# Eight-core linear attention and routed FFN: attention pairs, output projection, transposed loads and router sums re-ordered

### Which function is being tuned?

```python
def _L0_attn_ref(x, Wq, bq, Wk, bk, Wv, bv, Wproj, bproj, wq_feat, wk_feat):   # H=16, DH=64, F=256
    ...
    q_prime = jnp.exp(jnp.einsum('bnhd,df->bnhf', q, wq_feat))
    k_prime = jnp.exp(jnp.einsum('bnhd,df->bnhf', k, wk_feat))
    k_sum = k_prime.sum(axis=1)
    D_inv = 1.0 / (jnp.einsum('bnhf,bhf->bnh', q_prime, k_sum) + 1e-06)
    context = jnp.einsum('bnhf,bnhd->bhfd', k_prime, v)
    out = jnp.einsum('bnhf,bhfd,bnh->bnhd', q_prime, context, D_inv)
    return out.reshape(b, n, H * DH) @ Wproj + bproj

def _L0_ffn_ref(x, Wr, br, W1, b1, W2, b2):                                     # 8 experts, DFF=4096
    top1 = jnp.argmax(jnp.einsum('bh,he->be', x.mean(axis=1), Wr) + br, axis=-1)
    h = jax.nn.relu(jnp.einsum('bnh,bhf->bnf', x, W1[top1]) + b1[top1][:, None, :])
    return jnp.einsum('bnf,bfh->bnh', h, W2[top1]) + b2[top1][:, None, :]

x = x + _L0_attn_ref(_layernorm(x), ...)
x = x + _L0_ffn_ref(_layernorm(x), ...)
```

### Which lines change?

- The two attention batches of slot 1 of each query step T = 36 to 63 are issued apart, in slots 1 and 3; VectorE takes the second half of a tile's statistics ahead of its first eviction of the query product instead of behind it.
- No projection starts at T = 64 by itself: projection 28 is spread over T = 64 and 65, beside the last features, and 29, 30 and 31 follow at T = 66, 67 and 68. Tiles 30 and 31 get transposed-attention buffers of their own.
- The first transposed loads of y are issued at T = 63, and the others are placed ahead of the last transposes of attention; x1 and y stores of the last four tiles come behind all of these.
- The router takes tiles 30 and 31 from x1 (after the residual) with rstd as the moving operand, plus a product with nmr, instead of from the normalized rows of tile 31; GpSimd sums tiles 0 to 29.
- ScalarE's and VectorE's programs of the last steps are written out in the matching order.

```diff
+    attT += [bvw(16384 + 4096 * i, 128, 2048).rearrange("p (c t) -> p c t", t=256)
+             for i in range(2)]
...
-    FEAT_Q, ATT_Q = (0, 5, 8, 13), (1, 5, 10, 13)
+    FEAT_Q, ATT_Q = (0, 5, 8, 13), ((1, 0), (3, 0), (5, 1), (5, 1), (10, 2), (10, 2), (13, 3), (13, 3))
...
-    FEAT_E, ATT_E = (0, 4, 8, 12), (1, 5, 9, 13)
+    FEAT_E, ATT_E = (0, 4, 8, 12), tuple((k, k // 4) for k in (1, 1, 5, 5, 9, 9, 13, 13))
+    PLAN_S = [{0: (r, 0, 4), 4: (r, 4, 8), 8: (r + 1, 0, 4), 12: (r + 1, 4, 8)} for r in (0, 2)]
...
-    LDY = {0: ((0, 0), (0, 1)), 1: ((0, 2),), 2: ((0, 3), (1, 0)), 3: ((1, 1), (1, 2)),
-           4: ((1, 3),)}
...
+    def att_buf(u):
+        return attT[u % 2 + (2 if u >= NH - 2 else 0)]
+
+    def out_tile(T):
+        return T - 36 if T < 2 * NG + NH else max(T - 37, NH - 4)
...
         ldxq(0)
-        for T in range(2 * NG, T_END + 1):
+        for T in range(2 * NG, 2 * NG + NH):
...
-            if T == 2 * NG + NH:
-
+            if T == 2 * NG + NH - 1:
                 sp.wait_ge(s_c[0][3], 2 * NG + NH)
                 for b in range(2):
                     sp.wait_ge(s_yst[b], 16 * 4)
-            for k, r in LDY.get(T - 2 * NG - NH, ()):
-                ldy(k, r)
-            if 0 <= T - 36 < NH:
+                ldy(0, 0)
+            if 0 <= T - 37:
+                y_store(T - 37)
+            if T == 2 * NG + NH - 1:
+                ldy(0, 1)
+            if 0 <= T - 36:
                 x1_store(T - 36)
+        tpa(NH - 3)
+        ldxB(NH - 2)
+        for k, r in ((0, 2), (0, 3), (1, 0)):
+            ldy(k, r)
+        tpa(NH - 2)
+        ldy(1, 1)
+        ldy(1, 2)
+        ldxB(NH - 1)
+        tpa(NH - 1)
+        y_store(NH - 5)
+        ldy(1, 3)
+        for u in range(NH - 4, NH):
+            x1_store(u)
+            y_store(u)
...
                 if norm:
                     residual(u - 1, 3)
-                chain_kq(T, 0, 2)
                 if norm:
                     stats_y(u - 1, 1)
+                chain_kq(T, 0, 2)
                 taken(m - 1)
...
-        pe.wait_ge(s_ysum, 2 * (NH - 1))
+        pe.wait_ge(s_ysum, 2 * (NH - 2))
         pe.wait_ge(s_ms, 5)
         for c in range(8):
-            i_r = pe.matmul(PF[0][:, c:c + 1], ysum[:, c * 128:(c + 1) * 128], onesf[:, 0:1],
-                            start=(c == 0), stop=False, skip_group_check=True)
-
-        for t in range(2):
-            pe.wait_ge(s_ap[1], 2 * (NH - 1) + t + 1)
-            for c in range(8):
-                i_r = pe.matmul(PF[0][:, c:c + 1],
-                                xn[1][:, t * D + c * 128:t * D + c * 128 + 128], onesb[:, :],
-                                start=False, stop=(t == 1), skip_group_check=True)
+            pe.matmul(PF[0][:, c:c + 1], ysum[:, c * 128:(c + 1) * 128], onesf[:, 0:1],
+                      start=(c == 0), stop=False, skip_group_check=True)
+        for u in (NH - 2, NH - 1):
+            pe.wait_ge(s_res, 4 * u + 4)
+            pe.wait_ge(s_rs, NH + u + 1)
+            for t in range(2):
+                for c in range(8):
+                    pe.matmul(PF[0][:, c:c + 1],
+                              xB[u % 4][:, t * D + c * 128:t * D + c * 128 + 128],
+                              rstd[u % 2][:, t:t + 1], start=False, stop=False,
+                              skip_group_check=True)
+            pe.wait_ge(s_nm, NH + u + 1)
+            for t in range(2):
+                i_r = pe.matmul(PF[0][:, 0:8], onesf[:, :],
+                                nmr[u % 2][:, t:t + 1].to_broadcast([128, 8]), start=False,
+                                stop=(u == NH - 1 and t == 1), skip_group_check=True)
```

More of the change, by code:

```diff
@@ L81, in build_program @@
     b1sel = sb("b1sel", [128, 32], F32)
-    onesb = sb("onesb", [128, 1], BF16)
     idxw = sb("idxw", [128, 1], I32)
@@ L399, in tpa @@
             sp.wait_ge(s_qt, 4 * (u + 1))
-            if u >= 2:
+            if 2 <= u < NH - 2:
                 sp.wait_ge(s_pj, 4 * (u - 1))
-            sp.dma_start_transpose(out=attT[u % 2].rearrange("p c (t k) -> p (c t) k", k=128),
+            sp.dma_start_transpose(out=att_buf(u).rearrange("p c (t k) -> p (c t) k", k=128),
                                    in_=attk[u % 2]).then_inc(s_ta[u % 2], 16)
@@ L423, in sp_prog @@
         ldxq(0)
-        for T in range(2 * NG, T_END + 1):
+        for T in range(2 * NG, 2 * NG + NH):
             if T % 2 == 0 and (T - 30) // 2 < NG:
                 ldxq((T - 30) // 2)
-            if 0 <= T - 35 < NH:
+            if 0 <= T - 35:
                 tpa(T - 35)
-            if 0 <= T - 34 < NH:
+            if 0 <= T - 34:
                 ldxB(T - 34)
@@ L433, in sp_prog @@
                 sp.dma_start(out=wrc, in_=wrc_d[:, :]).then_inc(s_wr, 16)
-            if 0 <= T - 37 < NH:
-                y_store(T - 37)
-            if T == 2 * NG + NH:
+            if T == 2 * NG + NH - 1:
                 sp.wait_ge(s_c[0][3], 2 * NG + NH)
@@ L592, in norm_y @@
                 act.wait_ge(s_yst[L % 2], 16 * ((L - NH) // 2))
-                act.wait_ge(s_ysum, 2 * (L - NH - 1))
+                act.wait_ge(s_ysum, 2 * min(L - NH - 1, NH - 2))
             if q == 0 and L < NH + 2:
@@ L613, in act_prog @@
                     ln_rstd(T + 4)
-        for T in range(2 * NG + 4, T_END + 1):
+        for T in range(2 * NG + 4, 2 * NG + NH):
             f = 8 * (T - 2)
-            feats, unit = T < 2 * NG + 2 + NH, T < 2 * NG + NH
             L = NH + T - 37
             norm = L >= NH
[L619 to L639, removed]
-                ln_rstd(L)
[L641 to L653, removed]
+            exp(f)
+            snap_ab(T, 0, 1)
+            exp(f + 1)
+            snap_ab(T, 0, 6)
+            snap_ab(T, 0, 7)
+            exp(f + 2)
+            exp(f + 3)
+            if norm:
+                ln_rstd(L)
+            exp(f + 4)
+            exp(f + 5)
+            if norm:
+                for q in range(4):
+                    norm_y(L, q)
+            exp(f + 6)
+            exp(f + 7)
+        for T in range(2 * NG + NH, 2 * NG + NH + 2):
+            for i in range(8):
+                exp(8 * (T - 2) + i)
+                if T == 2 * NG + NH and i == 3:
+                    ln_rstd(2 * NH - 5)
+        for L in range(2 * NH - 5, 2 * NH - 2):
+            if L > 2 * NH - 5:
+                ln_rstd(L)
+            for q in range(4):
+                norm_y(L, q)
+        ln_rstd(2 * NH - 2)
+        ln_rstd(2 * NH - 1)
+        for L in range(2 * NH - 2, 2 * NH):
+            for q in range(4):
+                norm_y(L, q)
         for b in range(2):
@@ L906, in dve_prog @@
         ln_nmr(1)
-        dve.memset(onesb[:, :], 1.0)
         for b in range(2):
@@ L976, in stats_y @@
             aggr(NH + u, t)
-        for T in range(2 * NG + 2, T_END + 1):
+        for T in range(2 * NG + 2, 2 * NG + NH):
             m = 4 * (T - 2)
             u = T - 36
-            unit, proj, norm = T < 2 * NG + NH, 0 <= u < NH, u >= 1
+            proj, norm = u >= 0, u >= 1
             if u < 0:
@@ L990, in dve_prog @@
                 taken(m + 2)
-            elif unit:
+            else:
                 if norm:
                     residual(u - 1, 3)
-                chain_kq(T, 0, 2)
                 if norm:
                     stats_y(u - 1, 1)
+                chain_kq(T, 0, 2)
                 taken(m - 1)
@@ L1011, in dve_prog @@
                 taken(m + 2)
[L1012 to L1026, removed]
+        u = NH - 5
+        m = 4 * (2 * NG + NH - 2)
+        residual(u, 3)
+        taken(m - 1)
+        stats_y(u, 1)
+        residual(u + 1, 0)
+        taken(m)
+        taken(m + 1)
+        ln_nmr(NH + u)
+        residual(u + 1, 1)
+        taken(m + 2)
+        taken(m + 3)
+        residual(u + 1, 2)
+        taken(m + 4)
+        stats_y(u + 1, 0)
+        taken(m + 5)
+        residual(u + 1, 3)
+        taken(m + 6)
+        taken(m + 7)
+        residual(u + 2, 0)
+        residual(u + 2, 1)
+        stats_y(u + 1, 1)
+        residual(u + 2, 2)
+        residual(u + 2, 3)
+        ln_nmr(NH + u + 1)
+        stats_y(u + 2, 0)
+        residual(u + 3, 0)
+        residual(u + 3, 1)
+        stats_y(u + 2, 1)
+        residual(u + 3, 2)
+        residual(u + 3, 3)
+        ln_nmr(NH + u + 2)
+        stats_y(u + 3, 0)
+        residual(u + 4, 0)
+        stats_y(u + 3, 1)
+        residual(u + 4, 1)
+        ln_nmr(NH + u + 3)
+        stats_y(u + 4, 0)
+        residual(u + 4, 2)
+        dve.wait_ge(s_res, 4 * NH - 1)
+        bn(2 * NH - 1, xB[(u + 4) % 4], 2)
+        residual(u + 4, 3)
+        dve.wait_ge(s_res, 4 * NH)
+        bn(2 * NH - 1, xB[(u + 4) % 4], 3)
+        aggr(2 * NH - 1, 1)
+        ln_nmr(2 * NH - 1)
         def y_combine(k, step):
@@ L1430, in outproj @@
                 i_p = pe.matmul(CO[half],
-                                attT[u % 2][:, dc, t * 128:(t + 1) * 128],
+                                att_buf(u)[:, dc, t * 128:(t + 1) * 128],
```

(32 more changed lines are left out.)

### What did one profiled run look like?

The page is one execution under the profiler, slowest core; times in us unless marked ns, Lnnn a source line. Parts: engine busy times, 40 slices in busy tenths (PEclk is TensorE's granted clock), DMA queues, the critical chain, the costliest instruction groups (busy, mean ns, idle before and its releaser), DMA issues.

```text
span 2764.8 us, 55444 instructions; the slowest of 8 cores (2756.3 to 2764.8 us)
## 1 busy us (share of the span) xinstructions
PE 2652.3 (96%) x18597; PEld 1431.7 (52%) x18850; DVE 1552.1 (56%) x3099; ACT 1145.7 (41%) x1605; POOL 551.7 (20%) x306
## 2 busy tenths in 40 slices
PE   3999999989999999879999999999999999999999
PEld 2666666666666666434444444444444444444444
DVE  5766666566777777755555545555643333333343
ACT  2677777776767667634444444444300000000000
POOL 2111111013454455521000000000022222211221
PEclk9999999999999999989999999999999999999999
DMA  9656565467887887886454244355955555555553
GB/s 200 190 156 153 155 155 154 109 133 205 226 226 224 230 230 217 211 180 144 122 137 115 92 115 122 98 128 128 228 166 163 171 177 183 183 175 172 160 170 131
DMA packets 349650, 458.51 MB, mean 166 GB/s; under 512 B 210352, under 2 KB 282304, under 8 KB 337088
## 3 DMA queue, kind: packets, MB, share of 16 engines
q1 hardware_dynamic: 327568, 395.41, 50.8%
q0 software_dynamic: 12592, 25.97, 6.5%
q10 hardware_dynamic: 9216, 33.56, 3.0%
HBM read 249.64 MB, written 180.36 MB: 156 GB/s over the span
## 4 chain that ended last, share of the span: by engine, by line
PE 93%; issue 2%; DVE 2%; DMA 2%; SPq 1%; ACT 1%; DVEq 0%; ACTq 0%; POOL 0%; POOLq 0%
PE pc L1411 12%; PE pc L1492 12%; PE pa L1492 10%; PE pc L1430 8%; PE pc L1537 6%; PE pf L1547 6%; PE pa L1537 6%; PE pf L1492 6%; PE pc L1547 6%; PE pc L1403 5%; PE pa L1547 4%; PE pf L1268 2%; PE pf L1314 2%; PE pa L1335 2%; PE pa L1292 2%; PE pa L1411 2%
## 5 line engine op out<-in xcount | busy, mean ns | idle before, releaser
L557 ACT ACTIVATE arena<-pf 128x1024 bf16<-128x1024 f32 x512 | 503.3, 1022 | 171.2 <-PE pf L1314 97.3
L1411 PE MATMUL pc<-arena 128*128 128x256 bf16 x3072 | 379.7, 274 | 36.9 <-DMA arena<-arena 33.2
L1492 PE MATMUL pc<-arena 128*128 128x512 bf16 x1507 | 381.4, 380 | 11.4 <-DMA arena<-w,idxh 9.7
L1411 PEld LDWEIGHTS pc<-arena 128*128 128x128 bf16 x3072 | 283.1, 98 | 97.8 <-issue 67.2
L1492 PE MATMUL pa<-arena 128*128 128x512 bf16 x1252 | 315.6, 380 | 2.7 <-ACT arena L685 1.0
L1710 POOL TENSOR_TENSOR arena<-arena,ctxT 128x1024 f32<-128x1024 f32 x64 | 150.2, 2368 | 602.6 <-DMA arena<-x1scr 592.4
L1492 PEld LDWEIGHTS pc<-arena 128*128 128x128 bf16 x1536 | 150.2, 98 | 192.1 <-issue 11.8
L1430 PE MATMUL pc<-arena 128*128 128x512 bf16 x962 | 232.6, 384 | 15.9 <-DMA arena<-arena 5.9
L1104 DVE SCALAR_TENSOR_TENSOR arena<-pf,arena 128x512 bf16<-128x512 f32 x192 | 132.7, 691 | 161.7 <-ACT arena L685 81.0
L1492 PEld LDWEIGHTS pa<-arena 128*128 128x128 bf16 x1280 | 125.3, 98 | 153.3 <-issue 3.3
L1492 PE MATMUL pf<-arena 128*128 128x512 bf16 x753 | 195.0, 379 | 0.8
(11 more groups left out here) (127 smaller groups left out, 3396.6 us busy)
## 6 DMA issues: line engine op xcount, KB each, us to landing
arena<-x SPq DMA_DIRECT2D x64, 1024.0 KB, 6.8
hscr<-arena SPq DMA_DIRECT2D x128, 512.0 KB, 3.3
arena<-hscr SPq DMA_DIRECT2D x64, 1024.0 KB, 7.9
x1scr<-arena SPq DMA_DIRECT2D x32, 1024.0 KB, 5.2
out<-arena ACTq DMA_DIRECT2D x64, 512.0 KB, 7.8
arena<-x1scr SPq DMA_DIRECT2D x31, 1024.0 KB, 12.4
xqscr<-arena SPq DMA_DIRECT2D x16, 1792.0 KB, 8.6
arena<-xqscr SPq DMA_DIRECT2D x16, 1792.0 KB, 11.6
```

What stands on the lines that cost most here:

```text
L557: act.activation(qk[f % 4], PF[f % 2][:, :], AF.Exp).then_inc(s_exp, 1)
L1411: i_m = pe.matmul(bank[:, jj * 256:(jj + 1) * 256], wt[:, dc, c:c + 128], xt[:, dc, :], start=(first and dc == 0 and jj == 0), stop=(dc == ...
L1492: i_m = pe.matmul(bank, wt[:, dc, :], mv[:, dc, :], start=(first and dc == 0), stop=(dc == 3), skip_group_check=True)
```

### How long did it take before?

| what | value |
|---|---|
| time, median of 3 runs | 2766.45 us (2765.17 to 2869.32) |
| the profiled execution's own time | 2766.39 us |
| its span (slowest core) | 2764.8 us |
| PE busy | 2652.3 us (96%) |
| VectorE busy | 1552.1 us (56%) |
| ScalarE busy | 1145.7 us (41%) |
| GpSimd busy | 551.7 us (20%) |
| chain that ended last | PE 93%, issue 2%, DVE 2%, DMA 2%, SPq 1%, ACT 1% |

### What happened to the run time?

The kernel now needs 0.63% more time.

| | before | after |
|---|---|---|
| time, median of 7 runs, us | 2766.7 | 2786.07 |
| ratio to before, 95% interval | | 1.0063 [1.0050, 1.0076] |
| profiled execution's own time, us | 2766.39 | 2783.18 |
| span of its slowest core, us | 2764.8 | 2781.6 |

The kernel became slower by 0.63%, about 17 us. The ratios leave out the executions in which one die showed a lower clock and the medians count them, which is why the ratio says 17 us where the medians are 19 apart, and why the second experiment, with only two other executions, is given by these two times.

What follows compares the result with a forecast made beforehand. The prediction took TensorE to bound the query steps and a chain through DMA transposes in SyncE's queue the tail. It summed 2766.4 + 1 (steps) - 8 (last projection) = 2759.4, router 0 to -1 beside it; forecast 2759 us, 2751 to 2768.

Steps and rivals of the forecast that it cites:

- the router term: From last projection to FFN, 19 us: float32 products replace 2.9 us of normalizing at about equal length, saving 0 to 1 us.
- The steps at +1 us: Query steps: the split attention pair and VectorE's statistics ahead of the eviction cost 1 us over all 28 steps.
- The way given for the other side: VectorE's new order makes TensorE wait 0.3 us in each of 28 steps, queued y loads hold the last transpose: 2774 us.
- can give back almost nothing: Query steps: TensorE is busy 98.29 of 100 us, so issuing one attention pair apart gains almost nothing.
- The last attention no longer behind a late transpose: Tail: with half a projection each in T = 64 and 65, the last attention runs at about 1153 us, before at 1164.35.
- The last transpose issued 6 us earlier: Tail, SyncE's queue: the last attention transpose is issued near 1164 us instead of 1169.87.
- The last projection ended 8 us earlier: End of tail: the last projection ends near 1178 us instead of 1186.1.
- the better clock: Last projection: after a shorter TensorE idle it runs at a better clock than before, when it took 9.38 us.

Runs made afterwards that it cites:

- the second experiment: Kernel after the change with only the attention pair put back together in slot 1, VectorE's new statistics order kept: 2775.66 and 2776.23 us, 0.26% over the kernel before.

### Why was the prediction wrong?

The forecast was 2759 us from 2766, made of +1 us in the query steps, -8 us up to the end of the last projection and 0 to -1 us in the router. The time measured was 2786 us, 0.63% above the kernel before. **The main cause is the router term.** The float32 products that take tiles 30 and 31 from x1 stand one after another between the last projection and the choice of the expert. They fill 13.55 us and their nmr products 1.74 us, and that way grew from 8.6 to 19.3 us in the median core. Putting the old sums back alone took the time from 0.63% to 0.29% above the kernel before and the whole way from the last projection to the FFN from 27.6 to 20.5 us; leaving out the products of one of the two tiles took it to 0.36%. The second cause is the half attention pair moved from slot 1 to slot 3 of each query step, and the third miss is a gain that did not come, in the last projection.

Point by point:

- **"The new router sums replace 2.9 us of normalizing by float32 products of about the same length": this step failed most.** The old sums had 8 float32 products (16 records, 1.84 us) and 16 bf16 ones. The new ones have 8, 32 and 4. The price of one stood in the trace of the kernel before: 1.84 / 8 = 0.23 us, so 32 are 7.4 us. They took 13.55 us, as the clock fell under them: record to record 0.112 us for the first eight products at a granted clock of 1.00, 0.214 us for the others at 0.50, the lower level of 1.2 GHz. Both halves of the error were size: a count not made, and the full-clock price. The other side was too small as well: what the new products replaced took 5.4 us, as TensorE waited for more than the 2.9 us of normalizing. About 1 us more of the 10.7 is a wait for GpSimd's sums, which now end behind the last projection. The weight loads probably set the pace of these products: they too are busy 16 of 16 us. No variant took them apart from the rest, so this is not shown. The Trainium skill, "TensorE: Matmul & The Clock Gate", section "Weight-path perf modes — Fast Weight Load (FWL) and DoubleRow", says that the fast load of 128 columns isn't had for float32. The trace agrees in kind, without telling the weight load from the rest of a float32 product: at the lower level a product with bf16 weights took 0.027 us in the kernel before and one with float32 weights 0.427 us.
- **The steps at +1 us: undersized.** They cost 4.8 us (18.09 against 17.93 us in 28 steps make 4.5). The way given for the other side, that VectorE's statistics ahead of the eviction make TensorE wait in slot 3, was real, at 0.21 us, but only with the second half behind that slot: with the pair together it vanished and the step fell to 17.82 us. The wait that wasn't seen is the one for the quotient, another 0.28 us in slot 5 by the starts of the records (0.14 before the change), since the second half comes 2.2 us after the first. The slack of a step was read from the busy share, 98.29 of 100 us, where it doesn't show. The same split with its second half in slot 2 gives 17.63 us a step and takes 12 us from the start of T = 64, so "can give back almost nothing" was wrong too: the hidden gaps of the kernel before were worth 0.3 us a step, 7 to 8 us in all.
- **The last attention no longer behind a late transpose: right in kind.** It ran 23.2 us after the beginning of T = 64, 30.3 before. The forecast was 19; features and exps waited for each other in turn in these two steps, a pair every 2.75 us.
- **The last transpose issued 6 us earlier: nearly right,** 5.2 us (30.6 us after T = 64 began, 35.8 before; forecast 29.9).
- **The last projection ended 8 us earlier: this step failed too.** It ended 49.9 us after T = 64 began, 49.8 before, in the median core. It lacked two things. The transpose ahead of it took 10.4 us to land instead of 6.8, so the projection started 2.0 us earlier and not 6. And the better clock did not come: 4.4 us of it ran at the lower clock instead of 1.7, and it took 9.2 us instead of 7.9. With the second half of the pair moved out of slot 3 the same stretch took 46.5 to 47.5 us in three variants, with it there 49.9 and 50.5; why the tail depends on it is open. So the order may be worth 2 to 3 us. In every variant with the new order the last transpose took 9.5 to 11.0 us to land in the median core; whether the loads of y around it do this wasn't tried.
- **Not forecast: the FFN.** From its first product to the end it took 1562.2 us, 1559.8 before. Its first products ran at 0.50 in both kernels. On the four cores of the new kernel that got the full clock back 8 to 9 us behind the first product this part took 1562.2 to 1565.2 us, on the four that got it back after 3 to 4 us 1560.2 to 1562.3. Before the change one core of eight was of the first kind (1561.9 us). That the new router sums cause it is not shown: with them and the pair in slot 2 the median was 1560.8 us.
- **Not forecast: GpSimd.** Its sums of y end behind the last projection, 0.35 us on the slowest core and 0.8 in the median core, and TensorE waits for them. With the old router sums put back it waits some 6 us, and with the pair moved out of slot 3 2 to 3 us, which hid part of the gain of those variants.

With the router sums and the attention pair both put back, the kernel took 2765.5 us, ratio 0.9989 [0.9978, 1.0000]: these two carry the loss. What stays is the share between the products themselves and the lower clock they meet. By the records, 32 products at 0.223 us would be 7.1 us of the 13.55, and the lower clock the other 6.4; no variant kept the clock up.

### What carries over to other kernels?

Here every small product behind the last large one was on the path at its full length. Count such products, and take the price of one from the trace, at the clock that is granted there. Where a change puts work between products, follow each semaphore that the moved piece posts to its next reader; half a pair one slot later made the quotient late, one slot earlier it filled a gap. An idle time of zero between matmuls doesn't mean that none waited: look at the starts of single records. And where TensorE becomes faster, look at what it will wait for next: here it was GpSimd's sums, each time.

### What did the runs show of the hardware?

- The granted clock fell from 1.00 to 0.50 in a stream of float32 products, up to then all with one moving column, 1.9 to 3.4 us after the first of them on the eight cores, with TensorE counted busy throughout. On one of the cores it had been idle for only 0.14 us ahead of the stream. The clock then stayed at 0.50 to the stream's end, on the slowest core for 15 us in which TensorE was never idle. In the variants with the old router sums, where the clock was already at 0.50 after 6 us of idle time, the eight products took 3.54 us instead of 1.92.
- A product of this form with 128x128 float32 weights takes 0.223 us at full clock and 0.427 at the lower level, one with bf16 weights 0.027 us at the lower level. The Trainium skill, "FP8 and Floating Point Precision", section "TensorE Precision Notes", gives true float32 four passes through the array. The records here show two for each product, which doesn't tell how many passes a record covers.
- A DMA transpose of the same 128x2048 tile landed after 6.6 us in one kernel and 9.4 us in the other, with the DMA engines at a share of 1.11 and 1.14 (6.8 and 10.4 us in the median core).
